# A table of experts' weights and the residual's factor brought to all partitions by DRAM loads with a partition step of zero instead of matmuls with a selector and copies

### What does this kernel compute?

```python
xn = _layernorm(x)                                   # x: (8, 2048, 2048) f32
x  = x + attn(xn, ...) + ffn(xn, router_w, Wa, Wb)

def attn(x, ...):
    h = layernorm(x, ln1_w, ln1_b) @ in_w + in_b
    y = ssm_heads(h.reshape(B, T, 16, 128), A, Bm, Cm, Dm) @ out_w + out_b   # h' = A h + B u; y = C h' + D u
    x = x + y
    return x + gelu(layernorm(x, ln2_w, ln2_b) @ w1 + b1) @ w2 + b2          # hidden 8192

def ffn(x, router_w, Wa, Wb):                        # 8 experts of rank 128, top 2
    norm = maximum(norm(x), 1e-12)
    routing = softmax(x / norm @ router_w)
    rw, sel = top_k(routing, 2);  rw = rw / sum(rw)
    combine = sum(one_hot(sel, 8) * rw[..., None], axis=1)
    out = 0
    for e in range(8):
        out = out + combine[:, e, None] * (x @ Wa[e] @ Wb[e])
    return out
```

### Which lines change?

The 9 rows of `cb9` are stored once to a DRAM table `cb_spill`, by the queue of SyncE. From there a load whose source has a partition step of zero brings one row's segment of 512 tokens (bf16) to all 128 partitions of `cbbc`, one load for each unit. `cbbc` has four buffers instead of two; the load for unit n + 4 is issued behind the store of unit n. One more such load fills `is2_bc` with 2048 tokens after the last unit's matmuls. The selector and what builds it on GpSimd, the 32 + 4 matmuls and the 32 + 4 copies of ScalarE are gone. The static order no longer has their steps, and spreads the units over its slots with that much less cost in them. A unit now waits for the product of the unit two before it (`v_wa`), which frees its PSUM bank, and VectorE waits for the load (`cbl`).

```diff
@@ -30,23 +30,23 @@
 
     "cq", "cg", "xld0", "xld1", "xld2", "xld3", "wld0", "wld1",
     "mt0", "mt1", "wal0", "wal1", "wal2", "wal3",
-    "qr0", "qr1", "ql", "ow0", "ow1", "wbl0", "wbl1", "w1l0", "w1l1",
+    "cbs", "cbl0", "cbl1", "cbl2", "cbl3", "isl", "qr0", "qr1", "ql", "ow0", "ow1", "wbl0", "wbl1", "w1l0", "w1l1",
     "w2r0", "w2r1", "w2r2", "w2r3", "w2f0", "w2f1",
     "gx0", "gx1", "gx2", "gx3", "gx4", "gx5",
     "qo0", "qo1", "qo2", "qo3", "qo4", "qo5",
 
-    "g_sel", "g_ident",
+    "g_ident",
 
     "v_const", "v_lwf", "v_st", "v_nb", "v_tr", "v_rt", "v_lg", "v_comb",
     "v_ub", "v_pr", "v_res", "v_pad", "v_pp", "v_sc", "v_y", "v_ctmb",
     "v_cb8", "v_wa", "v_z", "v_z15", "v_s1", "v_s2", "v_lo", "v_vr", "v_mb", "v_x1", "v_x2", "v_e", "v_o",
     "v_f",
 
-    "a_ln", "a_rs", "a_norm", "a_tr", "a_rt", "a_is2", "a_u", "a_pp",
-    "a_w", "a_y", "a_cb", "a_xq", "a_ms", "a_ln2", "a_rs2", "a_x", "a_h",
-
-    "p_tr", "p_rt", "p_pre", "p_is2", "p_u", "p_pp", "p_w", "p_sc", "p_y",
-    "p_cbt", "p_cb", "p_wa", "p_z", "p_st", "p_e",
+    "a_ln", "a_rs", "a_norm", "a_tr", "a_rt",  "a_u", "a_pp",
+    "a_w", "a_y", "a_xq", "a_ms", "a_ln2", "a_rs2", "a_x", "a_h",
+
+    "p_tr", "p_rt", "p_pre", "p_u", "p_pp", "p_w", "p_sc", "p_y",
+    "p_cbt", "p_wa", "p_z", "p_st", "p_e",
     "p_h", "p_o", "p_f",
 )
 
@@ -116,15 +116,10 @@
     yield 0.0, [("ctmb",)]
     yield 0.5, [("cbt", 0)]
     yield 0.5, [("cbt", 1)]
-    yield 0.22, [("cbbc", 0)]
     for n in range(32):
         for k2 in range(8):
-            if k2 == 4 and n < 31:
-                yield 0.22, [("cbbc", n + 1)]
             yield 0.44, [("wam", n, k2)]
         yield 0.0, [("waev", n)]
-    for g in range(NSEG):
-        yield 0.22, [("is2", g)]
 
 
 def ssm_order():
@@ -215,6 +210,8 @@
     d_b2 = nc.dram_tensor("b2_p", [128, NT], F32, kind="ExternalInput").ap()
     d_rsp = nc.dram_tensor("r_spill", [128, 8 * D], BF16).ap()
 
+    d_cb = nc.dram_tensor("cb_spill", [9, T_TOK], BF16).ap()
+
     es = ExitStack()
 
     def sbt(n, sh, dt):
@@ -227,7 +224,6 @@
     ident_b = sbt("ident_b", [128, 128], BF16)
     rwb = sbt("rwb", [128, NT * 8], BF16)
     cb9 = pool1[0:9, 13568:15616]
-    sel9 = sbt("sel9", [9, 9 * 128], BF16)
     ctm = sbt("ctm", [128, NT * 9], F32)
     ctmb = sbt("ctmb", [128, NT * 9], BF16)
     ln1w_c = sbt("ln1w_c", [128, NT], F32)
@@ -390,7 +386,8 @@
         return pt[1][:, 1024 + (g % 2) * 512:1536 + (g % 2) * 512]
 
     def cbbc(g):
-        return pool1[:, 11520 + (g % 2) * 512:12032 + (g % 2) * 512]
+        c = 11520 + g * 512 if g < 2 else 15360 + g * 512
+        return pool1[:, c:c + 512]
 
     def stg(g):
         return pool1[:, 12544 + (g % 2) * 512:13056 + (g % 2) * 512]
@@ -474,11 +471,26 @@
                                      (inb_c, d_inb), (b1_c, d_b1), (outb_c, d_outbp),
                                      (b2_c, d_b2)):
                         e.dma_start(out=dst[:, :], in_=src[:, :]).then_inc(s["cq"], 16)
-        for e_ in range(8):
-            for g in range(NSEG):
-                e.wait_ge(s["v_wa"], 4 * e_ + g + 1)
-                e.dma_start(out=d_rsp[:, e_ * D + g * SEG:e_ * D + (g + 1) * SEG],
-                            in_=stg(g)).then_inc(s[f"qr{g % 2}"], 16)
+        e.wait_ge(s["v_cb8"], 2)
+        e.dma_start(out=d_cb[:, :], in_=cb9[0:9, :]).then_inc(s["cbs"], 16)
+
+        def spread(n):
+
+            src = bass.AP(d_cb.tensor, (n // 4) * T_TOK + (n % 4) * SEG, [[0, 128], [1, SEG]])
+            e.dma_start(out=cbbc(n % 4), in_=src).then_inc(s[f"cbl{n % 4}"], 16)
+
+        e.wait_ge(s["cbs"], 16)
+        for n in range(4):
+            spread(n)
+        for n in range(32):
+            e.wait_ge(s["v_wa"], n + 1)
+            e.dma_start(out=d_rsp[:, n * SEG:(n + 1) * SEG],
+                        in_=stg(n)).then_inc(s[f"qr{n % 2}"], 16)
+            if n < 28:
+                spread(n + 4)
+        e.wait_ge(s["p_wa"], 32)
+        e.dma_start(out=is2_bc, in_=bass.AP(d_cb.tensor, 8 * T_TOK, [[0, 128], [1, T_TOK]])
+                    ).then_inc(s["isl"], 16)
         e.wait_ge(s["qr0"], 256)
         e.wait_ge(s["qr1"], 256)
         e.wait_ge(s["p_y"], 64)
@@ -503,15 +515,6 @@
     def gpsimd(e):
         e.dma_start(out=ln1b_cb[:, :], in_=d_ln1b[:, :]).then_inc(s["cg"], 16)
         e.dma_start(out=rwb[:, :], in_=d_rw.rearrange("p k e -> p (k e)")).then_inc(s["cg"], 16)
-        e.memset(sel9[:, :], 1.0).then_inc(s["g_sel"], 1)
-        e.wait_ge(s["g_sel"], 1)
-        e.affine_select(out=sel9[:, :], in_=sel9[:, :], compare_op=ALU.is_ge, fill=0.0,
-                        base=0, pattern=[[1, 9 * 128]], channel_multiplier=-128
-                        ).then_inc(s["g_sel"], 1)
-        e.wait_ge(s["g_sel"], 2)
-        e.affine_select(out=sel9[:, :], in_=sel9[:, :], compare_op=ALU.is_ge, fill=0.0,
-                        base=127, pattern=[[-1, 9 * 128]], channel_multiplier=128
-                        ).then_inc(s["g_sel"], 1)
         e.memset(ident_b[:, :], 0.0).then_inc(s["g_ident"], 1)
         e.wait_ge(s["g_ident"], 1)
         e.affine_select(out=ident_b[:, :], in_=ident_b[:, :], compare_op=ALU.not_equal,
@@ -789,22 +792,13 @@
                     i = e.matmul(pt[1][0:9, 1024 + tt * 128:1024 + (tt + 1) * 128],
                                  ctmb[:, t * 9:(t + 1) * 9], ident_b[:, :], start=True, stop=True)
                 i.then_inc(s["p_cbt"], 1)
-            elif st[0] == "cbbc":
-                n = st[1]
-                e_, g = n // 4, n % 4
-                if n == 0:
-                    e.wait_ge(s["v_cb8"], 2)
-                    e.wait_ge(s["g_sel"], 3)
-                elif n >= 2:
-                    e.wait_ge(s["v_wa"], n - 1)
-                e.matmul(waps(g), sel9[0:9, e_ * 128:(e_ + 1) * 128],
-                         cb9[0:9, g * SEG:(g + 1) * SEG], start=True, stop=True
-                         ).then_inc(s["p_cb"], 1)
             elif st[0] == "wam":
                 n, k2 = st[1:]
                 e_, g = n // 4, n % 4
-                if k2 == 0:
-                    e.wait_ge(s["a_cb"], n + 1)
+                if n == 0 and k2 == 0:
+                    e.wait_ge(s["v_cb8"], 2)
+                elif n >= 2 and k2 == 0:
+                    e.wait_ge(s["v_wa"], n - 1)
                 if g == 0 and k2 in (0, 4):
                     w = 2 * e_ + k2 // 4
                     e.wait_ge(s[f"wal{w % 4}"], 16 * (w // 4 + 1))
@@ -813,21 +807,13 @@
                                  A(k, g * SEG, (g + 1) * SEG), start=(k == 0), stop=(k == NT - 1))
                 if k2 == 7:
                     i.then_inc(s["p_wa"], 1)
-            elif st[0] == "is2":
-                g = st[1]
-                if g < 2:
-                    e.wait_ge(s["v_wa"], 31 + g)
-                else:
-                    e.wait_ge(s["a_is2"], g - 1)
-                e.matmul(waps(g), sel9[0:9, 1024:1152], cb9[0:9, g * SEG:(g + 1) * SEG],
-                         start=True, stop=True).then_inc(s["p_is2"], 1)
 
         for m in range(NT):
             if m == 0:
                 e.wait_ge(s["v_y"], 32)
                 e.wait_ge(s["a_y"], 32)
             if m == 1:
-                e.wait_ge(s["a_is2"], 4)
+                e.wait_ge(s["v_wa"], 32)
             if m >= 2:
                 e.wait_ge(s["v_z"], m - 1)
             e.wait_ge(s[f"ow{m % 2}"], 16 * (m // 2 + 1))
@@ -1102,11 +1088,12 @@
                 n = st[1]
                 g = n % 4
                 e.wait_ge(s["p_wa"], n + 1)
+                e.wait_ge(s[f"cbl{g}"], 16 * (n // 4 + 1))
                 if n >= 2:
                     e.wait_ge(s[f"qr{g % 2}"], 16 * (n // 2))
                 e.tensor_tensor(stg(g), waps(g), cbbc(g), ALU.mult).then_inc(s["v_wa"], 1)
 
-        e.wait_ge(s["a_is2"], 4)
+        e.wait_ge(s["isl"], 16)
         e.wait_ge(s["p_wa"], 32)
         for m in range(15):
             e.tensor_tensor(A(m, 0, D), A(m, 0, D), is2_bc, ALU.mult).then_inc(s["v_res"], 1)
@@ -1244,17 +1231,8 @@
                 e.wait_ge(s["p_y"], 4 * h + 4 - r)
                 e.activation(Br(h, r), yps(r), AF.Copy
                              ).then_inc(s["a_y"], 1)
-            elif st[0] == "cbbc":
-                n = st[1]
-                e.wait_ge(s["p_cb"], n + 1)
-                if n >= 2:
-                    e.wait_ge(s["v_wa"], n - 1)
-                e.activation(cbbc(n % 4), waps(n % 4), AF.Copy).then_inc(s["a_cb"], 1)
-            elif st[0] == "is2":
-                g = st[1]
-                e.wait_ge(s["p_is2"], g + 1)
-                e.activation(seg(is2_bc, g), waps(g), AF.Copy).then_inc(s["a_is2"], 1)
-
+
+        e.wait_ge(s["cbs"], 16)
         e.wait_ge(s["qr0"], 256)
         e.wait_ge(s["qr1"], 256)
         for m in range(15):
```

### What does the profiler show before the change?

How to read it: one execution, slowest core, us unless ns; L and a number is a source line. 1 busy time by engine, 2 the same in 40 slices (tenths; PEclk the granted TensorE clock), 3 DMA queues, 4 the chain that set the end, 5 groups by cost and what they waited for, 6 DMA issues and landing times.

```text
span 2719.6 us, 31986 instructions; the slowest of 8 cores (2712.1 to 2719.6 us)
## 1 busy us (share of the span) xinstructions
PE 2638.9 (97%) x13340; PEld 1221.8 (45%) x13340; DVE 704.6 (26%) x781; ACT 402.4 (15%) x449; POOL 152.0 (6%) x283
## 2 busy tenths in 40 slices
PE   5899988999999999999999999999999999999999
PEld 3544444434444444444444444444444444444454
DVE  6510134435566402301300310220230131031023
ACT  4512333311113210010001001001001000100100
POOL 1000000000000000000000000000000000000000
PEclk9899999999999999999999999999999999999999
DMA  9330122322212223113213213212311321321488
GB/s 227 101 59 1 22 42 44 57 84 39 38 33 32 47 37 56 24 32 58 35 24 59 39 20 55 39 24 37 56 24 32 58 35 24 58 39 20 62 226 300
DMA packets 59354, 156.32 MB, mean 57 GB/s; under 512 B 9552, under 2 KB 15696, under 8 KB 56656
## 3 DMA queue, kind: packets, MB, share of 16 engines
q0 software_dynamic: 41504, 95.47, 22.2%
q1 hardware_dynamic: 17712, 58.81, 6.6%
HBM read 228.75 MB, written 20.97 MB: 92 GB/s over the span
## 4 chain that ended last, share of the span: by engine, by line
PE 91%; DMA 4%; issue 2%; DVE 2%; ACT 1%; SPq 0%; DVEq 0%; POOL 0%; ACTq 0%; POOLq 0%
PE pt_b L899 16%; PE pt_a L899 16%; PE pt_b L917 14%; PE pt_a L917 14%; PE pt_a L662 7%; PE pt_a L836 4%; PE pt_b L836 4%; PE pt_b L812 3%; DMA bufB<-x 3%; PE pt_a L859 2%; PE pt_b L859 2%; PE pt_a L776 1%; DMA pool<-in_w_p 1%; PE pt_b L946 1%; PE pt_a L946 1%
## 5 line engine op out<-in xcount | busy, mean ns | idle before, releaser
L899 PE MATMUL pt_b<-bufB,pool 128*128 128x512 bf16 x2048 | 447.3, 379 | 0.0
L899 PE MATMUL pt_a<-bufB,pool 128*128 128x512 bf16 x2048 | 447.2, 379 | 0.0
L917 PE MATMUL pt_b<-pool 128*128 128x512 bf16 x1792 | 395.9, 379 | 0.0
L917 PE MATMUL pt_a<-pool 128*128 128x512 bf16 x1792 | 395.9, 379 | 0.0
L1165 DVE TENSOR_TENSOR bufA<-pt_a,bufA 128x2048 bf16<-128x2048 f32 x48 | 110.0, 2291 | 884.5 <-PE pt_a L917 884.5
L899 PEld LDWEIGHTS pt_a<-bufB,pool 128*128 128x128 bf16 x2048 | 200.3, 98 | 241.7
L899 PEld LDWEIGHTS pt_b<-bufB,pool 128*128 128x128 bf16 x2048 | 200.0, 98 | 242.1
L917 PEld LDWEIGHTS pt_b<-pool 128*128 128x128 bf16 x1792 | 175.3, 98 | 211.5
L917 PEld LDWEIGHTS pt_a<-pool 128*128 128x128 bf16 x1792 | 175.0, 98 | 211.8
L662 PE MATMUL pt_a<-bufA,pool 128*128 128x512 bf16 x1024 | 232.2, 388 | 1.6 <-DVE pool L1055 1.3
L1285 ACT ACTIVATE pool<-pt_a,b_c 128x2048 bf16<-128x2048 f32 x32 | 62.9, 1967 | 1141.5 <-PE pt_a L899 1141.4
(11 more groups left out here) (186 smaller groups left out, 1626.5 us busy)
## 6 DMA issues: line engine op xcount, KB each, us to landing
pool<-w_p POOLq DMA_DIRECT2D x64, 512.0 KB, 5.0
pool<-w_p POOLq DMA_DIRECT2D x112, 256.0 KB, 3.6
pool<-x SPq DMA_DIRECT2D x16, 1024.0 KB, 10.6
bufB<-x SPq DMA_DIRECT2D x32, 512.0 KB, 17.3
out<-bufB SPq DMA_DIRECT2D x32, 512.0 KB, 16.4
pool<-in_w_p POOLq DMA_DIRECT2D x16, 512.0 KB, 7.2
pool<-out_w_p POOLq DMA_DIRECT2D x16, 512.0 KB, 5.0
pool<-wa_p POOLq DMA_DIRECT2D x16, 256.0 KB, 6.7
```

The source lines that it names most:

```text
L899: i = e.matmul(pt[mh % 2][:, g * SEG:(g + 1) * SEG], w1sl(mh)[:, k * 128:(k + 1) * 128], B(k, g * SEG, (g + 1) * SEG), start=(k == 0), sto ...
L917: i = e.matmul(pt[m % 2][:, g * SEG:(g + 1) * SEG], w2ring(n)[:, k * 128:(k + 1) * 128], pool2[:, k * D + g * SEG:k * D + (g + 1) * SEG], ...
```

### What were the times without the change?

| | before |
|---|---|
| time, median of 3 runs | 2719.76 us (2719.26 to 2794.53) |
| profiled execution, its own time | 2721.1 us |
| its span, slowest core (4) | 2719.6 us (cores 2712.1 to 2719.6) |
| granted TensorE clock of the cores | 0.995 to 0.996 |
| PE busy | 2638.9 us (97%) |
| PEld busy | 1221.8 us (45%) |
| DVE busy | 704.6 us (26%) |
| ACT busy | 402.4 us (15%) |
| POOL busy | 152.0 us (6%) |
| chain that ended last | PE 91%, DMA 4%, issue 2%, DVE 2%, ACT 1% |

### What did the forecast say?

TensorE was taken to bound the kernel and the stage. Matmuls 7.9 us, waits 1.0 and 0.9, factor 1.8 more make 11.6 us; less 2.5 for gaps, 2719.8 - 9.1 = 2710.7 us. Predicted: 2710.5 us, range 2704 to 2718.

### What happened to the run time?

New time over old: 0.9963, so close to no change.

| | before | after |
|---|---|---|
| time, median of 8 runs each | 2720.7 us | 2710.96 us |
| ratio after / before | | 0.9963, 95% interval 0.9953 to 0.9974 |
| span of the profiled execution, slowest core | 2719.6 us (core 4) | 2709.2 us (core 1) |
| stage of the state space model, median of the 8 cores | 285.0 us | 275.9 us |
| from there to the last matmul, median of the 8 cores | 2121.8 us | 2121.8 us |

The account below looks back on a forecast made before the run.

Parts of the forecast that it names:

- 36 matmuls at 0.218 us, 7.9 us: State space stage, TensorE's queue: 36 matmuls of 512 columns go, each priced as in a dense stretch, worth 7.9 us.
- 1.0 us for VectorE ahead of the first and 0.9 us for a copy: TensorE's waits around the removed matmuls, for VectorE before the first and for a copy, were to go too.
- 2.7 us for the factor at the end of the stage: Four matmuls for the residual's factor hold TensorE's queue 2.7 us; 0.9 us was already counted, so 1.8 us more.
- 2.5 us taken back for gaps that open: Removed matmuls also filled gaps left by dependent steps; some stay open, so about 2.5 us of gain is lost, an estimate.
- The loads stay off the path: Unit loads, issued four units ahead (some 30 us), and the factor's load beside a 14 us projection tile cost nothing.
- The danger of a lower clock: Less filler lowers TensorE's granted clock from 0.97 to about 0.92 over the 280 us stage, costing some 14 us: 2725 us.

### Why the time fell by what it did

The main cause is that 36 matmuls with the 9-row selector left the queue of TensorE, which is the limit of the stage; the copies on ScalarE and the DMA loads that replace them weigh next to nothing. The stage is the time from the first matmul of the state space model to the first of the output projection, median of the eight cores. With the order of the other steps held as it was (the old order), it fell from 285.0 to 275.1 us, and runs that each took one thing away split these 9.9 us:

- the four matmuls and copies for the residual's factor: 3.2 us (285.0 to 281.8 us),
- the 32 copies of the experts' weights on ScalarE and the wait for them: 0.2 us (281.8 to 281.6 us), no more than the scatter,
- the 32 matmuls themselves: 6.5 us (281.6 to 275.1 us).

The change also re-spaces the remaining steps (the new order), and gives about 0.8 us back by that, which is not clear of the scatter of the cores: the changed kernel's stage takes 275.9 us. The remaining 2121.8 us of the kernel did not move.

**The forecast.** It took 9.1 us off the time of before, which gives 2710.7 us, and named 2710.5 us. The median is 2710.96 us, and the stage gave 9.1 us. That it fits so closely is luck, since misses of both signs cancel. The 32 matmuls of the units at 0.218 us, less 2.5 us for gaps, make 4.5 us and measured 6.5; the waits of 1.9 us around the matmuls of the units measured 0.2 with the copies; the factor's 2.7 us measured 3.2; and the order, put at nothing, took 0.8 us.

- *36 matmuls at 0.218 us, 7.9 us.* The right term. The price is that of 128-row matmuls in a dense stretch, 1024 in 223.6 us. In place a selector matmul took 0.41 us between expert matmuls, since its weight load did not run a step ahead. What the 32 cost on balance was 6.5 us in the old order and 8.4 us in the new one. The Trainium skill, page "TensorE: Matmul & The Clock Gate", section "Back-to-back issue gap", gives a formula for an isolated matmul, by which 512 columns at the full clock take 216 ns, an estimate, and a smaller figure, about 131 ns, for a stream of weight loads and matmuls. In this case's stream of 128-row matmuls the trace has 0.216 us, so the measurement bears out the formula and not the figure for a stream; around the selector's matmuls neither holds.
- *1.0 us for VectorE ahead of the first and 0.9 us for a copy.* The step that failed. The first 1.0 us is VectorE's cast of the second half of the table, and now the first expert matmul waits for the same cast, for 1.0 us (core 0). The copies with all their waits are worth 0.2 us by measurement.
- *2.7 us for the factor at the end of the stage.* Right, 3.2 us measured. It missed that the granted clock fell behind these waits on four of eight cores (0.74 over the last 6.5 us of the stage on core 0) and stays up without them.
- *2.5 us taken back for gaps that open.* Right in kind and near in size. With all 36 matmuls and copies gone and no step placed differently, TensorE's idle time in the stage rose from 30.95 to 34.08 us (core 1), 3.1 us; on core 0 the scan's waits for VectorE grew from 3.5 to 6.3 us in it. The units' 32 selector matmuls alone, put back with nobody reading them, closed 4.3 us of gaps in the old order (34.08 to 29.74 us) and 2.3 us in the new one (34.74 to 32.43 us). What the forecast did not see is that the new order opens gaps of its own. In the changed kernel, at 34.74 us, the growth stands elsewhere: the wait of the scan's first matmuls for ScalarE's copy of `w` is 10.9 us where it was 7.2 (core 0). That wait comes from the order: it was 10.8 us with the selector's matmuls and copies all in place but the new order, in which the stage took 288.9 us, and 7.3 us with the loads in the old order.
- *The loads stay off the path.* Right. They landed in 3.4 us (median), one unit takes about 8 us, they are issued four units ahead, and no wait of VectorE in the stage ended with one. The factor's load took 5.9 us (core 1) beside a first tile of 14 us. The Trainium skill, page "DMA: Bandwidth & Descriptors", section "Rules for kernel authors", says that a source may be read repeatedly for a broadcast; the trace has 33 such loads.
- *The danger of a lower clock.* It did not come: 0.97 from 300 to 400 us before and after, and 0.99 over the stage. With the loads in the old order, even nine dependent matmuls alone at the end of the stage ran at the full clock.

**How the order came to matter.** The static order is made by a search for the lowest threshold of work in a slot at which all expert steps find a place. Without the selector's steps it falls from 0.88 to 0.84. A slot with a head's `w` matmuls is booked at 0.88. At the threshold 0.88 the search still adds one step behind it, in the shadow of ScalarE's copy (a pair of expert matmuls in eight heads, a selector's matmul in one); at 0.84 it adds none. In nine heads the scan's first matmuls then follow directly behind `w` and wait for the copy. Putting one pair of expert matmuls back between the two in these nine heads brought the wait from 10.9 to 6.9 us and the stage from 275.9 to 272.3 us, where nine pairs of 0.43 us predict 3.9 us. That the new order costs only 0.8 us in all, when this part of it costs 3.6, means that it gains about 2.8 us elsewhere; those places were not isolated. The traces of core 0, loads in the old order against the changed kernel, point to an end without a wait for an eviction (0.94 us), to smaller waits of the scan for VectorE (6.3 against 4.6 us) and to a smaller wait for a load of the heads' matrices (1.3 against 0.2 us), and this stays an argument.

### What carries over to other kernels?

A small matmul that only spreads a row is paid in the queue of TensorE, with its own weight load, and here 36 of them, with the waits around the last four, cost 9.7 us of a busy stage; a DRAM table and loads issued early take it off the path, while the 32 copies saved on an engine with room were worth 0.2 us. Where a static order is computed from estimated costs, compare the orders as well as the operations after every change: a threshold that moves by 5% can take the filler out of exactly the gap that needed it. Run the new work in the old order and the old work in the new one: here the new order cost 3.9 us with the old work and 0.8 us with the new, which a single comparison of before and after cannot show.

### What did the runs show of the hardware?

- A 9-row weight load between 128-row ones did not start a step ahead of its matmul: it took 0.09 us, behind 0.42 us of idle weight load, and the load behind it was late as well. The matmul cost 0.41 us of a dense stretch instead of 0.216. Its duration is hardly shorter for fewer rows (91 ns median against 98 ns). The Trainium skill, page "TensorE: Matmul & The Clock Gate", section "LDWEIGHTS (loading the stationary operand)", says that the time goes by the columns and not by the rows. For the rows the trace agrees within 7 ns; for the columns it does not: 16 loads of 9 columns and 128 rows, those of the table's transposes, took 88 ns (median) where loads of 128 columns took 98 ns. Whether the rows or the change from one form to the other keeps the 9-row load from starting early was not tried.
- A load that reads one 1 KB row for all 128 partitions landed in 3.4 us (median) where a store of 128 partitions with 1 KB each landed in 1.7 us. The first four, issued one directly behind the other, landed in 4.7 us or less on every core; the slowest of the 32, 7.6 to 8.5 us by core, were later ones, and why was not looked into. The load of the factor, 4 KB for each partition, took 5.9 us on core 1 and 3.8 to 8.2 us over the cores. All of it was hidden here.
